# A fused decoder layer on eight cores: rounding constants and LayerNorm sums change engines, and the written order of all five queues is replaced

## The chip, the cores and the metric

One Trainium2 chip, eight NeuronCores, one program on all of them. The batch of 64 sequences is cut into eight shares of eight; the cores exchange nothing. The metric is device microseconds of the slowest core. Engine names: PE is TensorE's matmul stream, PEld its weight loads, DVE is VectorE, ACT is ScalarE, POOL is GpSimd, SP is the queue that issues the DMAs.

## The reference

For every sequence (128 tokens of 256 features, float32):

```
x1 = x  + SelfAttention(LN(x))         # 16 heads of 16, causal, T5 relative bias, biases in qkv and proj
x2 = x1 + CrossAttention(LN(x1), ctx)  # padding mask over the 128 keys, queries masked too
y  = x2 + FFN(LN(x2))                  # gate/up 256 -> 704, SiLU(gate)*up, down 704 -> 256
LN(v) = (v - mean(v)) / sqrt(var(v) + 1e-5)
```

The three matrices of the FFN, and the activations that go into them, are quantised in blocks of 16 along the contraction: a block is divided by max|block|/6, each value is rounded to the grid 0, 0.5, 1, 1.5, 2, 3, 4, 6 (with its sign), and multiplied by the scale again. So a value below 2 is rounded to a multiple of 0.5, one up to 4 to a multiple of 1, and one above to a multiple of 2. Rounding to a multiple is done by adding a large constant c and subtracting it: the size of c sets the multiple, so c depends on the value.

## The kernel before, in words

Each core works on its eight sequences (batch b) in a software pipeline. Step t works on several of them at once: stage L (LayerNorm, q, k, v and row maxima of the self-attention) of batch t, stage A (scores, probabilities, values, projection, residual) of batch t-1, stage B (cross-attention) of batch t-2, C (its projection, residual, LayerNorm and quantisation) of t-3, D (gate and up) of t-4, E (down and store) of t-5. Thirteen steps, 0 to 12; L ends with step 7, so steps 5 to 7 carry all stages and the last steps ever fewer. Name and step stand together below: C_residual(9) is that piece in step 9, of batch 6.

Nothing is scheduled at run time. Every engine's block ends with a list of calls in program order (SP's is its list of DMAs), and the engines meet by semaphores alone. So a call that waits holds up everything behind it on its engine. Which of the two PSUM banks "work0" and "work1" a use takes is written in a string, USES, in the order of use.

Exact products are made of 16-bit halves: ACT writes the leading half of a PSUM result (`take`, `take_q`, `take_v`), DVE the rest (`rest`, `rest_q`, `rest_v`). Probabilities: ACT exponentiates a group of four heads (`exps`), ACT copies the leading half (`leading_probs`), POOL subtracts (`probabilities_lo`, the remainders of the POOL list), PE multiplies by v (`values_..`).

What the change touches:

- LayerNorm A (after the self-attention) and C (after the cross-attention), one each per batch. `add_to_residual` (L1367, DVE) adds the projection to the residual; `moments` (L1291, L1293) are two more DVE instructions, statistics of 256 values and their aggregation; `rsqrt_of_variance` (POOL, L376 to L394) makes the negated mean, the reciprocal root and their product from [128,1] operands; A is normalised by ACT (`normalise`, L668) and transposed by PE (B_yT), C by DVE inside `quantise_x` (L1374).
- The rounding constant. For h (128x704 per batch, batches 0 to 6) and for the four weight batches GATE, UP (128x1280), TAILS (64x512) and DOWN (128x1408): ACT writes |v|*ROUND (`magnitude`, L673), DVE takes the maximum with ROUND (`round_limit`, L1245; h_constants and batch_constant in the DVE list), then three passes y+c, y-c, times the scale (`round_units`, `round_batch`; parts 0, 1, 2), for h all on POOL, for the weights on POOL (L417, L420, L423) or DVE (L1275). The last batch's h goes another way (`round_negated`), which stays.
- The weight preparation in steps 0 to 3: 7 MB of loads issued by SP in a written order, the splitting of the attention weights (`weight_leading` on ACT, `weight_remainder` on POOL), quantisation of the FFN weights, and nine pieces of their transposition (`transpose_piece` on PE, `take_piece`, `piece_remainders`).

Of the kernel before, what the change touches and what calls it, by code (L numbers as in the profile page):

```python
# [30 lines left out]
P = 128  # L31
# [37 lines left out]
USES = ("L.xnT.0.1 A.ctxT.1.0 L.v.0.1 L.q.0.1 L.k.0.0 L.xnT.1.1 B.k.2.0 L.mT.0.1 B.v.2.0 A.ctxT.2.0 L.k.1.1 L.q.1.0 "  # L69
# [12 lines left out]
        "E.hT1.10.1 E.down.10.0 C.xqT.10.1 E.hT0.11.1 E.hT1.11.0 E.down.11.0 E.hT0.12.1 E.hT1.12.0 E.down.12.1").split()  # L82
# [34 lines left out]
def decoder_layer(nc, x, ctx, mask, wqk_a, wv_a, wp_a, bqk_a, bv_a, bp_a, table, wqk_b, wv_b, wp_b,  # L117
# [12 lines left out]
    with ExitStack() as stack:  # L130
# [66 lines left out]
        stats = {s: sb(f"stats_{s}", [P, 6]) for s in "LAC"}  # L197
        mv = {s: sb(f"mv_{s}", [P, 2]) for s in "LAC"}
        veps = {s: sb(f"veps_{s}", [P, 1]) for s in "LAC"}
        rstd = {s: sb(f"rstd_{s}", [P, 1]) for s in "LAC"}  # L200
        nmean = {s: sb(f"nmean_{s}", [P, 1]) for s in "LA"}
# [2481 lines left out]
```

## Time and profile before

| | us |
|---|---|
| median of 3 runs (lowest, highest) | 296.34 (294.94, 297.29) |
| the profiled execution | 293.48 |
| its span on the slowest core (core 3), first to last instruction | 291.4 |
| spans of the eight cores | 286.9 to 291.4 |
| busy in that span: PE / DVE / POOL / ACT | 244.7 / 225.8 / 182.1 / 166.6 |
| read by DMA | 7.25 MB, nearly all before 37 us |

The page's strip of the span in 40 slices of 7.3 us shows the busy tenths of each engine and the clock granted to TensorE:

```profile
PE   0794787867999999898999999999998988884655
DVE  2788998997578759986986788689788778658591
ACT  4884663664975766666756664676366742712130
POOL 5516959689755764867359757856766872860600
PEclk9997578979999999999999999999999999686997
DMA  5899400000000000000000000000000000000000
```

A digit is tenths of the slice. Three stretches can be told apart: the filling of the pipeline and the weight preparation (to about 73 us), the full pipeline (to about 235 us), and the emptying.

### The profile page before, as it was taken

Reading aid. Unit: us, or ns where it says so; the run is one execution under the profiler, and the core shown is the slowest. Engines: PE = TensorE matmul, PEld = TensorE weight load, DVE = VectorE, ACT = ScalarE, POOL = GpSimd, SP = SyncE. Lnnn points to the kernel's source line nnn. Section 1 sums busy time; section 2 is a strip of 40 time slices with the busy share of each in tenths; the row PEclk is TensorE's granted clock in tenths of the full one; section 3 lists DMA queues with packets and bytes.
Section 4 is the critical chain, followed back from the end, with each engine's and each line's share of the span. In section 5 each row is a group of like instructions: output and inputs, shape, how many; then the busy total and the mean of one; then the engine's idle time right before and its main releaser. Section 6 shows DMA issues by size and latency. Waiting matters only on the chain.

```text
span 291.4 us, 7766 instructions; the slowest of 8 cores (286.9 to 291.4 us)
## 1 busy us (share of the span) xinstructions
PE 244.7 (84%) x3082; PEld 165.5 (57%) x3082; DVE 225.8 (77%) x477; ACT 166.6 (57%) x361; POOL 182.1 (62%) x227
## 2 busy tenths in 40 slices
PE   0794787867999999898999999999998988884655
PEld 0562455565587666665766776667666755343233
DVE  2788998997578759986986788689788778658591
ACT  4884663664975766666756664676366742712130
POOL 5516959689755764867359757856766872860600
PEclk9997578979999999999999999999999999686997
DMA  5899400000000000000000000000000000000000
GB/s 100 208 294 253 147 0 3 3 0 2 0 2 2 2 3 3 2 0 2 2 18 6 1 3 20 0 2 2 20 2 1 20 2 1 2 18 0 18 17 19
DMA packets 8632, 8.78 MB, mean 30 GB/s; under 512 B 979, under 2 KB 7700, under 8 KB 8598
## 3 DMA queue, kind: packets, MB, share of 16 engines
q1 hardware_dynamic: 8598, 8.30, 10.3%
q8 instruction: 24, 0.39, 0.6%
q14 instruction: 10, 0.08, 0.1%
HBM read 7.25 MB, written 1.05 MB: 28 GB/s over the span
## 4 chain that ended last, share of the span: by engine, by line
PE 59%; DVE 18%; POOL 7%; ACT 4%; DMA 4%; issue 4%; SPq 2%; POOLq 0%; DVEq 0%
PE gu L1972 8%; PE work L1870 6%; PE scoreT L1935 6%; PE work L1882 6%; PE pv L1950 5%; PE work L1991 5%; PE score L1895 4%; DMA raw_qk_B<-wqk_b 4%; PE work L1858 3%; POOL probs_lo L438 3%; PE scoreT L1928 3%; PE score L1904 3%; DVE negmax_B L1336 2%; PE scoreT L1917 2%; PE scoreT L1918 2%
## 5 line engine op out<-in xcount | busy, mean ns | idle before, releaser
L438 POOL TENSOR_TENSOR probs_lo<-probs,probs_hi 128x512 f16<-128x512 f32 x64 | 76.9, 1212 | 33.6 <-ACT probs_hi L732 33.5
L725 ACT ACTIVATE probs<-scoreT 128x512 f32<-128x512 f32 x64 | 36.3, 594 | 18.2 <-PE scoreT L1935 17.9
L732 ACT ACTIVATE probs_hi<-probs 128x512 f16<-128x512 f32 x64 | 39.0, 629 | 0.4
L1972 PE MATMUL gu<-wgu,xqT 128*128 128x512 f16 (+1 forms) x114 | 27.1, 376 | 0.5 <-DVE xqT L1300 0.5
L1991 PE MATMUL work<-wd,hqT 128*128 128x256 f16 (+1 forms) x144 | 21.2, 305 | 6.7 <-DVE hqT L1300 6.7
L1991 PEld LDWEIGHTS work<-wd,hqT 128*128 128x128 f16 (+1 forms) x144 | 14.2, 107 | 12.8 <-DVE hqT L1300 5.7
L1336 DVE TENSOR_REDUCE negmax_B<-score 128x8 bf16<-128x1024 f32 x16 | 19.5, 1218 | 2.0 <-PE score L1904 1.6
L1336 DVE TENSOR_REDUCE negmax_A<-score 128x8 bf16<-128x1024 f32 x16 | 19.5, 1221 | 1.6 <-PE score L1904 1.5
L401 POOL TENSOR_TENSOR xqy<-xqy,xc 128x256 f32<-128x256 f32 x7 | 5.1, 725 | 23.5 <-DVE xc L1254 23.5
L401 POOL TENSOR_TENSOR mlp<-mlp 128x704 f32<-128x704 f32 x7 | 11.7, 1673 | 12.3 <-DVE mlp L1245 12.3
L1870 PE MATMUL work<-xnT_A,split_qk_A 128*128 128x128 f16 x192 | 16.8, 241 | 0.0
L1972 PEld LDWEIGHTS gu<-wgu,xqT 128*128 128x128 f16 x114 | 10.9, 100 | 10.2 <-DVE xqT L1300 1.1
L688 ACT ACTIVATE hqT<-work 128x256 f16<-128x256 f32 (+1 forms) x16 | 7.6, 489 | 13.1 <-PE work L1981 13.0
L1870 PEld LDWEIGHTS work<-xnT_A,split_qk_A 128*128 128x128 f16 x192 | 14.4, 110 | 0.5 <-issue 0.3
L1950 PEld LDWEIGHTS pv<-vaug_B,probs_hi 128*128 128x128 f16 x256 | 12.2, 97 | 3.6 <-issue 1.5
L1935 PE MATMUL scoreT<-qm_A,khl_A 32*128 32x256 f16 x192 | 14.2, 283 | 0.0
L1917 PE MATMUL scoreT<-biasT,ident 128*128 128x512 f16 x32 | 13.2, 411 | 0.7 <-ACT probs L725 0.7
L1950 PE MATMUL pv<-vaug_A,probs_hi 128*128 128x17 f16 x256 | 12.9, 171 | 0.9 <-POOL probs_lo L438 0.8
L1950 PEld LDWEIGHTS pv<-vaug_A,probs_hi 128*128 128x128 f16 x256 | 11.7, 97 | 3.4 <-POOL probs_lo L438 1.9
L1895 PE MATMUL score<-bias_q,identb 128*128 128x512 bf16 x32 | 10.2, 403 | 3.8 <-DVE negmax_A L1336 3.8
L1935 PE MATMUL scoreT<-qm_B,khl_B 32*128 32x256 f16 x192 | 13.4, 271 | 0.0
L1950 PE MATMUL pv<-vaug_B,probs_hi 128*128 128x17 f16 x256 | 13.1, 171 | 0.3 <-POOL probs_lo L438 0.2
(249 smaller groups left out, 713.8 us busy)
## 6 DMA issues: line engine op xcount, KB each, us to landing
out<-outt SPq DMA_DIRECT2D x8, 128.0 KB, 1.7
ctxt<-ctx SPq DMA_DIRECT2D x1, 896.0 KB, 9.8
xt<-x SPq DMA_DIRECT2D x1, 768.0 KB, 14.4
mlp<-w_down SPq DMA_DIRECT2D x1, 704.0 KB, 7.4
mlp<-w_gate SPq DMA_DIRECT2D x1, 640.0 KB, 9.8
mlp<-w_up SPq DMA_DIRECT2D x1, 640.0 KB, 12.7
raw_qk_A<-wqk_a SPq DMA_DIRECT2D x1, 512.0 KB, 5.9
raw_qk_B<-wqk_b SPq DMA_DIRECT2D x1, 512.0 KB, 11.5
```

The lines of the kernel that those rows point to most:

```text
L438: nc.gpsimd.tensor_tensor(probs_lo[:, u % 4, :], probs[:, u % 4, :], probs_hi[:, u % 4, :], ALU.subtract).then_inc(sem("probs_lo"), 1)
L725: nc.scalar.activation(probs[:, u % 4, :], scoreT[u % 2][:, :], ACT.Exp).then_inc(sem("probs"), 1)
L732: nc.scalar.activation(probs_hi[:, u % 4, :], probs[:, u % 4, :], ACT.Copy).then_inc(sem("probs_hi"), 1)
L1336: nc.vector.tensor_reduce(negmax[OF[s]][:, p:p + 2, 0:HB], scores[:, :].rearrange("p (b h t) -> p b h t", b=2, h=HB), AX_X, ALU.max, negat ...
L1870: last = nc.tensor.matmul(bank[:, c * P:(c + 1) * P], split[OF[s], "qk"][:, wx, k, cols], src[:, sx, k, :], start=(s != "L" and k == 0 and ...
L1882: last = nc.tensor.matmul(bank[:, 0:D], src[:, sx, k, :], w[:, wx, k, :], start=(bias is None and k == 0 and wx + sx == 0), stop=(k == KT ...
L1895: nc.tensor.matmul(score[p % 2][:, :].rearrange("p (h t) -> p h t", h=HB), identb[:, :], mask_rhs, start=True, stop=False)
L1917: nc.tensor.matmul(bank[:, :], ident16[:, :], biasT[:, 0, HB * p:HB * (p + 1), :], start=True, stop=False)
L1935: last = nc.tensor.matmul(scoreT[p % 2][:, 2 * c * P:2 * (c + 1) * P], khl[s][rows, kp, c, :], qm[s][rows, :, qp, c, :], start=False, stop ...
L1950: last = nc.tensor.matmul(pv[:, head * VW:(head + 1) * VW], pr[:, u % 4, h * P:(h + 1) * P], vaug[s][:, vx, head, :], start=(px + vx == 0) ...
L1972: last = nc.tensor.matmul(bank[:, 0:2 * (c1 - c0)].rearrange("p (a f) -> p a f", a=2), xqT[:, sx, k, :], wgu[:, wx, k, :, c0:c1], start=(k ...
L1991: last = nc.tensor.matmul(bank[:, 0:D], hqT[0:w, sx, k, :], wd[0:w, wx, k, :], start=(k == 0 and wx + sx == 0), stop=(k == FT - 1 and (wx, ...
```

## The change

Four things change together.

1. The constant c of h and of the weights comes from two ACT passes: a square, scaled, then a copy with a bias, written as bfloat16 into the low halves of the same words (`coarse`). DVE's maximum goes. The three passes y+c, y-c, times scale read c through that strided bfloat16 view.
2. LayerNorm A and C: the residual's own DVE instruction also puts out the row sums (`accum_out`), POOL makes the negated mean of them (`negated_mean`), ACT makes the sum of squared deviations (`sum_of_squares`, a Square with bias and accumulator output), and POOL goes on from there with a variance that is D times as large; the factor sqrt(D) is put back where the transposed result is taken. The statistics pair goes. LayerNorm L is as before.
3. Weight passes move from POOL to DVE: GATE 2, UP 0, TAILS 1, TAILS 2, DOWN 2.
4. The lists of all five queues, and USES, are written anew.

```diff
+FLAT = 2.0 ** 23 * 2 / 3
+SQUARE = (2.0 ** 23 / (3 * 2.1 ** 2)) ** 0.5
+ROWS = D ** 0.5
+        def coarse(c):
+            return c.bitcast(BF16).rearrange("p (n x) -> p n x", x=2)[:, :, 0]
 # SP, order of the loads (before -> after)
-x0 ident wv_a table wqk_a x1 ctx0 consts wp_a w_gate wqk_b w_up x mask row w_down wv_b tails ctx wp_b
+ident x0 wv_a table wqk_a x1 consts wp_a ctx0 w_gate wqk_b tails x w_up row wv_b wp_b w_down mask ctx
 # POOL
+            def negated_mean(t, s, use):
+                pool.wait_ge(sem(f"work{work_of(t, use)}_free"), work_used(t, use) + 1)
+                nc.gpsimd.tensor_tensor(nmean[s][:, :], total[s][:, :], minus_share[:, :], ALU.mult).then_inc(sem(f"{s}_nmean"), 1)
             def rsqrt_of_variance(s, b):
+                else:
+                    pool.wait_ge(sem(f"{s}_squares"), b + 1)
+                    nc.gpsimd.tensor_tensor(veps[s][:, :], squares[s][:, :], eps_d[:, :], ALU.add).then_inc(sem(f"{s}_veps"), 1)
-                round_units("hq", b, hh[b % 2], hc, hq, hscale, part)
+                round_units("hq", b, hh[b % 2], coarse(hc), hq, hscale, part)
 # ACT
+            def sum_of_squares(s, b, src):
+                act.wait_ge(sem(f"{s}_nmean"), b + 1)
+                nc.scalar.activation(squared[:, :], src, ACT.Square, bias=nmean[s][:, 0:1], accum_out=squares[s][:, 0:1])\
+                    .then_inc(sem(f"{s}_squares"), 1)
+            def constant_of_square(name, n, v, c):
+                act.wait_ge(sem(f"{name}_y"), n + 1)
+                nc.scalar.activation(c, v, ACT.Square, scale=SQUARE).then_inc(sem(f"{name}_abs"), 1)
+                act.wait_ge(sem(f"{name}_abs"), n + 1)
+                nc.scalar.activation(coarse(c), c, ACT.Copy, bias=FLAT).then_inc(sem(f"{name}_c"), 1)
 # DVE
-            def round_limit(name, n, c):
-                dve.wait_ge(sem(f"{name}_abs"), n + 1)
-                nc.vector.tensor_scalar(c, c, ROUND, None, ALU.max).then_inc(sem(f"{name}_c"), 1)
             def add_to_residual(...)
-                nc.vector.scalar_tensor_tensor(dst, work[n][:, 0:D], 1.0 / WS, residual, ALU.mult, ALU.add)...
+                nc.vector.scalar_tensor_tensor(dst, work[n][:, 0:D], 1.0 / WS, residual, ALU.mult, ALU.add,
+                                               accum_out=total[s][:, 0:1]).then_inc(sem(f"work{n}_free"), 1)
             def A_residual(t), C_residual(t)
-                moments(...)
 # DVE list, steps 0 to 2: after batch_to_units(GATE)
-L_k(0) L_q(0) batch_constant(GATE) round_batch(GATE, 0) maxima_L01(0) B_k(2) bp_once L_xnT(1) maxima_L23(0) L_moments(2) batch_to_units(UP) prepare_masks piece_remainders(0)
+L_q(0) L_k(0) L_moments(2) maxima_L01(0) round_batch(GATE, 0) L_xnT(1) bp_once maxima_L23(0) B_k(2) batch_to_units(UP) prepare_masks round_batch(GATE, 2)
 # PE list, steps 1 and 2
-L_mT(0) scores_A01(1) transpose_piece(0) B_v(2) open_scores_A23(1) scores_A23(1) transpose_piece(1) values_A0(1) A_ctxT(2) values_A1(1)
+L_mT(0) scores_A01(1) B_v(2) A_ctxT(2) open_scores_A23(1) scores_A23(1) open_maxima_L01(1) values_A0(1) transpose_piece(0)
 # ACT list, step 2
-L_mT(1) take_piece(2) normalise_L(3) exps_A0(2) exps_A1(2) leading_A0(2) leading_A1(2) magnitude_batch(DOWN) exps_A2(2) take_piece(3) leading_A2(2) L_q(2) normalise_A(1)
+take_piece(2) exps_A0(2) normalise_L(3) exps_A1(2) leading_A0(2) leading_A1(2) magnitude_batch(DOWN) sqA_once(1) take_piece(3) L_q(2) exps_A2(2) normalise_A(1)
 # PE list, steps 9 and 10
-C_proj(9) maxima_B01(9) D_gate_up_2(9) E_hT0(9) E_hT1(9) open_maxima_B23(9) maxima_B23(9) E_down(9) B_mT(9) scores_B01(9) open_scores_B23(9) C_xqT(9) scores_B23(9) D_gate_up_0(10) values_B0(9) values_B1(9) D_gate_up_1(10) values_B2(10) values_B3(10) D_gate_up_2(10) C_attT(10) C_proj(10)
+C_proj(9) maxima_B01(9) E_hT0(9) open_maxima_B23(9) maxima_B23(9) E_hT1(9) D_gate_up_2(9) B_mT(9) open_scores_B01(9) scores_B01(9) E_down(9) open_scores_B23(9) scores_B23(9) C_xqT(9) values_B0(9) values_B1(9) D_gate_up_0(10) values_B2(10) D_gate_up_1(10) values_B3(10) C_attT(10) D_gate_up_2(10) C_proj(10)
 # POOL list, steps 9 and 10
-remainder_B0(9) remainder_B1(9) round_h_0(10) remainder_B2(9) remainder_B3(9) round_h_1(10) round_h_2(10) rsqrt_C(10)
+remainder_B2(9) remainder_B3(9) round_h_0(10) round_h_1(10) round_h_2(10) nmC_once(10) rsqrt_C(10)
```

(The lists stand here in short form; the middle steps change order in the same way.)

## Rows read from the trace of the kernel before

**Rows 1.** Windows from start to end; columns: length, each engine's busy (count), granted clock, DMA

```profile
0.00:22.00 22.00, 12.25 (x194) 8.71 (x194) 13.25 (x32) 15.20 (x26) 9.35 (x29) 1.00 0.79 201
22.00:40.00 18.00, 11.65 (x94) 6.89 (x95) 16.52 (x23) 9.35 (x18) 12.31 (x9) 0.62 0.56 159
22.00:73.00 51.00, 37.09 (x405) 25.39 (x405) 45.89 (x71) 28.30 (x57) 40.97 (x36) 0.80 0.20 58
73.00:235.60 162.60, 157.18 (x2199) 109.84 (x2198) 129.07 (x290) 106.51 (x242) 109.36 (x143) 1.00 0.02 5
235.60:291.40 55.80, 38.21 (x288) 21.58 (x285) 37.57 (x86) 16.60 (x38) 22.38 (x20) 0.85 0.03 10
```

**Rows 2.** Groups by line, DVE; after the bar: busy us, mean ns

```profile
L1245 DVE TENSOR_SCALAR mlp<-mlp 128x704 f32<-128x704 f32 x7 | 3.9, 554 | 0.5 <-ACT mlp L673 0.5
L1245 DVE TENSOR_SCALAR wc<-wc 128x1280 f32<-128x1280 f32 (+2 forms) x4 | 4.9, 1232 | 0.0
L1291 DVE BATCH_NORM_STATS2 stats_C<-raw_qk_B 128x6 f32<-128x256 f32 x8 | 3.4, 428 | 0.3
L1293 DVE BATCH_NORM_AGGREGATE mv_C<-stats_C 128x2 f32<-128x6 f32 x8 | 1.5, 182 | 0.3
L1275 DVE TENSOR_TENSOR mlp<-mlp,wc 128x1280 f32<-128x1280 f32 (+2 forms) x3 | 4.7, 1578 | 0.0
L1232 DVE SCALAR_TENSOR_TENSOR mlp<-mlp,winv 128x1280 f32<-128x1280 f32 (+2 forms) x4 | 5.8, 1455 | 0.1
```

**Rows 3.** Groups by line, POOL

```profile
L417 POOL TENSOR_TENSOR mlp<-mlp,wc 128x1280 f32<-128x1280 f32 x1 | 2.9, 2902 | 0.0
L420 POOL TENSOR_TENSOR mlp<-mlp,wc 64x512 f32<-64x512 f32 x1 | 1.3, 1265 | 0.0
L423 POOL TENSOR_TENSOR mlp<-mlp,wscale 128x1280 f32<-128x1280 f32 (+2 forms) x4 | 8.4, 2093 | 0.2
L378 POOL TENSOR_TENSOR nmean_A<-mv_A,minus_one 128x1 f32<-128x1 f32 x8 | 1.5, 188 | 0.0
L438 POOL TENSOR_TENSOR probs_lo<-probs,probs_hi 128x512 f16<-128x512 f32 x64 | 76.9, 1212 | 33.6 <-ACT probs_hi L732 33.5
```

**Rows 4.** Groups by line, ACT

```profile
L673 ACT ACTIVATE mlp<-mlp 128x704 f32<-128x704 f32 x7 | 5.5, 786 | 3.0 <-DVE mlp L1232 2.9
L673 ACT ACTIVATE wc<-mlp 128x1280 f32<-128x1280 f32 (+2 forms) x4 | 4.5, 1129 | 0.2 <-DVE mlp L1232 0.2
L673 ACT ACTIVATE xc<-xqy 128x256 f32<-128x256 f32 x1 | 0.4, 416 | 1.5 <-DVE xqy L1232 1.5
L668 ACT ACTIVATE xn<-raw_qk_A,nmr_A,rseen 128x256 f32<-128x256 f32 x8 | 4.8, 600 | 2.6 <-POOL nmr_A L394 2.6
L709 ACT ACTIVATE mT_A<-work 128x128 bf16<-128x128 bf16 x8 | 2.2, 277 | 4.3 <-PE work L1958 4.3
```

**Rows 5.** Timeline of DVE (start us, length us), three of step 0 and one of step 9

```profile
23.66 1.43 DVE L1245 TENSOR_SCALAR wc<-wc 128x1280 f32<-128x1280 f32 x1
25.12 1.49 DVE L1275 TENSOR_TENSOR mlp<-mlp,wc 128x1280 f32<-128x1280 f32 x1
26.53 1.22 DVE L1336 TENSOR_REDUCE negmax_A<-score 128x8 bf16<-128x1024 f32 x1
...
244.39 0.40 DVE L1374 TENSOR_SCALAR xqy<-raw_qk_B,mv_C,rstd_C 128x256 f32<-128x256 f32 x1
```

**Rows 6.** Timeline of PE: B_yT(2), E_down(9), D_gate_up_2(10); idle before and releaser in brackets

```profile
62.23 0.47 PE L1858 MATMUL work<-ident,xn 128*128 128x128 f32 x2 [2.30 <-ACT xn L668]
...
243.49 2.23 PE L1991 MATMUL work<-wd,hqT 128*128 128x256 f16 x18 [0.69 <-DVE hqT L1300]
...
257.73 1.14 PE L1972 MATMUL score<-wgu,xqT 128*128 128x384 f16 x6
```

**Rows 7.** The large ctx load: its issue on SP's queue; size and time to landing

```profile
23.99 0.57 SPq L346 DMA_DIRECT2D ctxt<-ctx  x1
...
ctxt<-ctx SPq DMA_DIRECT2D x1, 896.0 KB, 9.8
```

More of the change, by code:

```diff
@@ L412, in round_batch @@
             def round_batch(b, part):
[L414 removed]
+                y, c, rows, width = mlp[b][:, :], coarse(wc[b % 2][0:BATCH_ROWS[b], 0:BATCH_COLS[b]]), BATCH_ROWS[b], BATCH_COLS[b]
                 if part == 0:
@@ L1579, in _ @@
             batch_to_units(GATE)
+            L_q(0)
             L_k(0)
-            L_q(0)
-            batch_constant(GATE)
+            L_moments(2)
+            maxima_L01(0)
             round_batch(GATE, 0)
-            maxima_L01(0)
+            L_xnT(1)
+            bp_once()
+            maxima_L23(0)
             B_k(2)
-            bp_once()
-            L_xnT(1)
-            maxima_L23(0)
-            L_moments(2)
             batch_to_units(UP)
             prepare_masks()
+            round_batch(GATE, 2)
+            B_v(2)
+            batch_to_units(TAILS)
+            A_ctxT(2)
             piece_remainders(0)
-            B_v(2)
-            batch_constant(UP)
-            batch_to_units(TAILS)
-            piece_remainders(1)
-            A_ctxT(2)
+            round_batch(UP, 0)
             L_k(1)
+            L_q(1)
+            divide_A(1)
             L_moments(3)
-            batch_constant(TAILS)
-            divide_A(1)
-            L_q(1)
             L_v(1)
@@ L1609, in _ @@
             piece_remainders(2)
+            L_xnT(2)
             round_batch(TAILS, 0)
             A_residual(1)
+            round_batch(TAILS, 1)
+            round_batch(TAILS, 2)
             piece_remainders(3)
-            batch_constant(DOWN)
             L_q(2)
@@ L1627, in _ @@
             maxima_L01(2)
+            L_xnT(3)
             piece_remainders(5)
+            round_batch(DOWN, 2)
+            maxima_L23(2)
             L_moments(5)
-            maxima_L23(2)
-            L_xnT(3)
             B_yT(3)
@@ L1634, in _ @@
             B_k(3)
+            B_q(3)
             divide_B(3)
             B_v(3)
-            B_q(3)
+            maxima_B01(3)
+            C_attT(3)
             piece_remainders(7)
-            C_attT(3)
-            maxima_B01(3)
             C_residual(3)
+            A_ctxT(3)
+            maxima_B23(3)
             L_q(3)
-            maxima_B23(3)
-            A_ctxT(3)
             L_k(3)
+            C_quantise(3)
             divide_A(3)
             maxima_L01(3)
-            C_quantise(3)
             A_attT(3)
+            L_v(3)
+            A_residual(3)
             maxima_L23(3)
-            A_residual(3)
             piece_remainders(8)
-            L_v(3)
+            B_k(4)
             C_xqT(3)
+            B_yT(4)
             L_moments(6)
-            B_k(4)
-            B_yT(4)
+            L_xnT(4)
             divide_B(4)
-            L_xnT(4)
+            B_q(4)
             D_gated_0(4)
+            maxima_B01(4)
             C_attT(4)
-            B_q(4)
+            C_residual(4)
             D_gated_1(4)
-            maxima_B01(4)
-            C_residual(4)
+            maxima_B23(4)
+            L_k(4)
             B_v(4)
-            maxima_B23(4)
             C_quantise(4)
             L_q(4)
+            divide_A(4)
             D_gated_2(4)
-            L_k(4)
-            divide_A(4)
+            L_v(4)
             A_ctxT(4)
-            L_v(4)
             maxima_L01(4)
@@ L1781, in _ @@
             E_hT1(8)
+            A_ctxT(8)
             maxima_B23(8)
-            A_ctxT(8)
             E_hT0(8)
@@ L1808, in _ @@
             h_units(9)
+            E_store(9)
             C_xqT(9)
-            h_constants(9)
+            divide_B(10)
             D_gated_0(10)
-            E_store(9)
-            divide_B(10)
+            C_attT(10)
             D_gated_1(10)
-            C_attT(10)
+            C_residual(10)
             D_gated_2(10)
-            C_residual(10)
             E_hT1(10)
@@ L2625, in _ @@
             D_gate_up_1(11)
+            D_gate_up_2(11)
             E_hT0(11)
-            D_gate_up_2(11)
             E_hT1(11)
```

909 lines of the change are left out of this document (467 added, 442 removed), and 24 rows, old and new, of the table USES.

## The prediction, made before the changed kernel ran

> **What bounds the kernel now.** I read the windows by stage first, then the groups by line of the three elementwise engines, then the timelines where a stretch begins or ends. [rows 1] give PE's busy time in each stretch, and idle time is the rest. Full pipeline (73 to 235.6 us): 157.2 of 162.6 us busy at full clock, so at most 5.4 us can come out of it without less PE work, and the change takes no PE work away. Filling (22 to 73 us): PE 37.1 of 51.0, DVE 45.9; DVE is the fullest engine and PE waits. From 22 to 40 us, besides, the granted clock is 0.62. Emptying (235.6 to 291.4 us): PE 38.2 of 55.8, DVE 37.6; neither is full, and the time is a chain that goes from engine to engine. So PE bounds the middle, DVE mostly the beginning, latency the end. The first 22 us are set by loads and the bias table, and nothing that the change does is aimed there.
>
> **The parts, by engine.** *DVE loses* the maximum of the constant, 7 x 0.554 us for h and 4.9 us for the four weight batches, and 16 pairs of statistics at 0.428 + 0.182 us, 9.8 us [rows 2]: 18.6 us. *DVE gains* five weight passes: UP 0 and TAILS 1 are of the kind of the three additions (1.58 us on average), GATE 2, TAILS 2 and DOWN 2 have the shapes of the scaling pass (1.46 us on average) [rows 2]: 2 x 1.58 + 3 x 1.46 = 7.5 us. The accumulator output of 16 residuals is not in the trace. Its lower bound is nothing; its upper bound is the nearest tiny DVE instruction, the aggregation at 0.18 us, 2.9 us in all. I take half, 1.5. Net: about -9.6 us of 225.8.
>
> The statistic that comes out of a pass already paid for looks free in the listing. The Trainium skill (VectorE: DVE Perf Modes, section "Two Vector instructions with no wait between them") says that an instruction that also writes out its accumulator counts as two, the second being the read of it; no run so far shows one. By that the 2.9 would be nearer than 0, and DVE's net -8.2.
>
> *POOL loses* UP 0 (2.9), TAILS 1 (1.27) and three of the four scaling passes (3 x 2.09) [rows 3], 10.5 us, all in the filling; it gains a negated mean for C, 8 x 0.19 = 1.5 us (A had one already), and two memsets. Reading c with a stride of four bytes may cost or save; the rows bracket it: the remainder that reads float16 takes 1.21 us for 512 [rows 3], 2.36 ns per element, and the 1280-wide addition in float32 2.90, 2.27 ns. I take no change; POOL is idle for more than 50 us between 73 and 235.6 us [rows 1], which hides a tenth either way.
>
> *ACT gains* a second pass per constant, at the price of the first: 7 x 0.786 + 4.5 = 10.0 us [rows 4], and 16 squares of 256 columns: between 0.42 (a pass without [128,1] operands) and 0.60 us (with two), plus an accumulator output between nothing and 0.28 (its shortest pass) [rows 4]. I take 0.65, 10.4 us in all. ACT goes from 166.6 to about 187 us. In the full pipeline it is at 106.5 of 162.6 [rows 1] and gets some 12, so still the loosest engine there with POOL; that is the cover of this part. Without it (ACT in front of PE's next scores), those 12 us are what could come out.
>
> By row the maximum costs less on DVE (0.554 us) than the copy on ACT (0.786) [rows 2, 4]: the seven and four together 8.8 against 10.0 us. The Trainium skill (ScalarE: Activation LUTs, section "Rules for kernel authors") says just this, that max, add and multiply belong on VectorE and not on ScalarE. By the rule alone the exchange loses 1.2 us; by the windows the engine that is paid from has the time. No term below uses the rule.
>
> **On the path: beginning, -1.5 us.** Before, the first reduction of the maxima starts at 26.53 us, behind GATE's maximum (1.43) and addition (1.49) [rows 5]. Now the maximum is gone and the addition stands behind the reduction, with L_moments(2) (0.61, the statistics pair) put in front: 1.43 + 1.49 - 0.61 = 2.3 us earlier. Later in the filling the maxima of UP and TAILS go and GATE 2 and UP 0 come (-2 x 1.23 + 1.46 + 1.58 = +0.6), the moments inserted early are saved later (-0.6). So DVE reaches A_residual(1) some 2.3 us earlier. From there B_yT(2) hangs on LayerNorm A(1), where PE stood idle 2.30 us [rows 6]. The new LayerNorm takes away 0.61 and the order of POOL's mean (0.19), and adds POOL's mean, a square of 0.42 to 0.88 and two hand-overs: 0.1 to 0.6 us longer. Also sqA_once(1) stands behind DOWN's constant on ACT, whose second pass (at most 1.4 us, of the 4.5 for all) can hold it. 2.3 - 0.35 - half of 1.4 = 1.25; POOL's relief in the same stretch (10.5 us off 41.0 [rows 1]) I count as a quarter of a microsecond: 1.5. Bounds: -2.5 (ACT holds nothing) to +0.5.
>
> A stall is put in: A_ctxT(2) now stands in PE's list ahead of open_scores_A23(1), and the large ctx load is the last of the queue. Before, it was issued at 23.99 and landed 9.8 us later, 33.8 us [rows 7]; with the bytes in front of it the same or more it comes no earlier now. PE gets there at about 32: GATE 0 done near 26.6 [rows 5], GATE 1 on POOL 2.9, the remainder of wv_b 1.2 (the shape of a probability remainder) [rows 3], B_v(2) 1.2 (six matmuls of the width of E_down's 18 in 2.23 us [rows 6], at the clock of 0.62). So PE and all behind it wait nearly 2 us. It is free as long as DVE, which has the UP, mask, GATE 2 and TAILS passes (over 10 us) to do in that time, is what divide_A(1) waits for; I charge nothing and keep up to 2 us as the upper bound above. The mask load, put behind w_down, lands under that same cover. The ident load ahead of x0 shifts the first LayerNorm by about half a microsecond, while PE waits for the bias table anyway.
>
> **Middle, -1.4 us.** DVE falls from 129.1 to about 119 of 162.6 us (five maxima and 13 pairs, 10.7, less accumulators), so it answers sooner; ACT answers later. I give the change a quarter of the 5.4 us of idle time; bounds 0 to -4.
>
> **End, -1.7 us.** E_down(9), 2.23 us of PE, stood between the last row maxima and their transposition; it now comes behind scores_B01(9), and C_attT(10) comes ahead of D_gate_up_2(10), 1.14 us [rows 6]: 3.4 us less ahead of the last cross-attention. I count half, since the feed-forward of the same steps (POOL's three passes over h, the transposed xq) sets the meeting point at C_proj(10) too. The longer LayerNorm C is covered there: in both lists two reductions of maxima, 1.22 us each, stand on DVE between C_residual(9) and C_quantise(9), which began at 244.39 [rows 5]. The h constant at that end leaves DVE, but DVE's next piece waits for ACT: nothing. Bounds 0 to -2.5.
>
> Sum: -1.5 - 1.4 - 1.7 = -4.6 us. The profiled execution took 293.48 (span 291.4 and 2.1 around it) and would take 288.9; the median of the runs stands 2.9 above it, 296.34, so the forecast is 291.7.
>
> **Rivals.** *More than that:* if PE gets its work of 22 to 40 us without the gaps, the clock may stay up; 11.65 us busy at 0.62 [rows 1] are 7.2 at full, 4.4 less: 287.3. For it: DVE's order is freer there. Against: the ctx stall lies in the same stretch. *Spread out:* only the end gains; the filling meets the ctx stall and ACT's second pass, and the idle time of the middle stays, being spread over many short waits: 296.34 - 1.7 = 294.6. For it: the middle is 97% PE. *Slower:* ACT becomes the place where PE waits. At every LayerNorm ACT now stands at the head of its queue until POOL has made the mean, and POOL may be inside a remainder of 1.21 us [rows 3]; behind the square stand exponentials, and behind those PE's score banks. If 8 of the 16 such waits come through in full, +9.7 us: 296.34 - 4.6 + 9.7 = 301.4; from 4 on the gain is gone. For it: 20 us more on an in-order queue. Against: the ACT idle time in the middle, 56 us [rows 1]. *It does not do what it says* (a statistic costing as much as the pair it replaces): DVE's gain is then only the maxima, 8.8 less 7.5; that ends in "spread out" and has its chance there.
>
> **How the numbers follow.** Forecast 0.45, more 0.13, spread out 0.26, slower 0.16. About 1% (3.0 us) is what a measurement of this kernel can tell from no change. The forecast (287 to 293.5 with its bounds) lies under 293.4 but for 0.02; so faster 0.43 + 0.13 = 0.56, same 0.26 + 0.02 = 0.28, slower 0.16. Range 287 to 298: it leaves out most of "slower" and a little of "more".
>
> **What would show it.** Right: no DVE maximum at L1245, DVE near 216 us busy, ACT near 187, POOL near 173; the first negmax_A near 24.3 us; B_yT(2) near 60.7; the stretch up to the last stage shorter by little; C_proj(10) 1 to 2 us nearer to its E_down(9). Wrong: an idle time of PE released by ACT's probabilities or `xn` many times in the middle; a ctx wait of over 3 us with everything behind it late; a square with its accumulator over 0.9 us; POOL's 1280-wide passes longer than 2.9 us.

## The result, and the profile after

The changed kernel takes 292.06 us in the median of 4 runs (291.24 to 293.23), against 296.11 us for the kernel before (294.94 to 297.29, 4 runs): a ratio of 0.986, 95% interval 0.982 to 0.9901, so 4.1 us less. The forecast was 291.7 us. The two profiled executions say less than the medians: 293.48 us before and 293.23 after (the slowest of the four). Executions of one kernel differ by where TensorE's clock falls, and the profile of before was one of its quick ones; the experiments therefore carry more than the pair of profiles. All ratios leave out runs in a second, slower state, in which the cores of a die show a lower clock (7 of the 12 runs of e3_ln_undone, 3 of the 12 of e2_order_only).

| | forecast | profile after (core 5) |
|---|---|---|
| DVE busy | 216 | 212.7 |
| ACT busy | 187 | 185.5 |
| POOL busy | 173 | 171.8 |

The windows by stage of the kernel after, to be read beside [rows 1] (columns: stretch, its length, then busy time and number of instructions of PE, PEld, DVE, ACT and POOL, granted clock, DMA share, GB/s):

```profile
22.00:40.00 18.00, 12.37 (x105) 6.73 (x105) 16.08 (x23) 12.55 (x20) 9.04 (x9) 0.72 0.50 154
22.00:73.00 51.00, 39.05 (x436) 26.36 (x435) 44.45 (x69) 35.23 (x68) 32.98 (x36) 0.83 0.18 56
73.00:235.60 162.60, 158.43 (x2196) 109.78 (x2194) 121.83 (x279) 118.65 (x273) 111.47 (x148) 1.00 0.02 5
235.60:290.30 54.70, 38.77 (x262) 21.37 (x261) 32.87 (x75) 17.17 (x38) 19.07 (x20) 0.74 0.03 10
```

PE runs more matmuls in the filling than before (436 for 405) and fewer in the last stretch (262 for 288), so work comes earlier. The last stretch is as busy as before with less work (38.8 us, 38.2 before), for its clock is 0.74 (0.85 before); the second level of the clock, 1.2 of 2.4 GHz, is in force for half of it.

Where the time goes is read best from marks. This table has the start of five DVE instructions, as a mean over the eight cores of each profile:

| us | before | after | difference |
|---|---|---|---|
| first negmax_A | 26.0 | 23.6 | -2.4 |
| A_residual(1) | 57.8 | 56.2 | -1.6 |
| C_residual(3) | 87.0 | 85.7 | -1.3 |
| C_residual(9) | 238.5 | 234.8 | -3.7 |
| last C_quantise | 264.2 | 260.7 | -3.5 |
| last store of a result to SBUF | 286.1 | 285.0 | -1.1 |

The beginning gives 1.3 us and the middle 2.4. The last stage gives 2.4 back in this pair of executions: from C_residual(10) to the end of the span it takes 28.3 to 30.5 us on the cores before and 29.6 to 34.0 after, longest where the clock stays down. Two cores of the same execution of the kernel after, from 262 us to the end (same columns; core 3 first, then core 5):

```profile
262.00:292.00 30.00, 14.86 (x76) 8.05 (x73) 13.14 (x31) 5.97 (x13) 4.73 (x3) 0.80 0.04 14
...
262.00:292.00 30.00, 20.33 (x82) 10.52 (x79) 13.92 (x35) 6.20 (x13) 4.72 (x3) 0.56 0.04 13
```

The timeline of PE at the end of the same two cores, E_down(10), E_down(11) and E_down(12) (start, duration, then in brackets the idle time before and what ended it):

```profile
259.94 3.66 PE L2044 MATMUL work<-wd,hqT 128*128 128x256 f16 x18 [3.94 <-DVE hqT L1368]
272.94 3.00 PE L2044 MATMUL work<-wd,hqT 128*128 128x256 f16 x18 [3.26 <-DVE hqT L1368]
278.64 3.34 PE L2044 MATMUL work<-wd,hqT 128*128 128x256 f16 x18 [0.48 <-DVE hqT L1368]
...
261.32 3.35 PE L2044 MATMUL work<-wd,hqT 128*128 128x256 f16 x18 [3.94 <-DVE hqT L1368]
276.90 4.11 PE L2044 MATMUL work<-wd,hqT 128*128 128x256 f16 x18 [3.10 <-DVE hqT L1368]
283.55 4.11 PE L2044 MATMUL work<-wd,hqT 128*128 128x256 f16 x18 [1.08 <-DVE hqT L1368]
```

The first three are core 3, the others core 5. The same 18 matmuls took 2.23 us at full clock [rows 6]. Core 5 ends 5.6 us behind core 3 (spans 290.3 and 284.7); some 2 us of that it was behind already at C_residual(9).

### The profile page after: what moved, and what is told of

Read it like the earlier page. It is cut to its first block, busy times and chain, and to the rows that moved or that the text cites. A ratio compares the mean times of both kernels' runs of the same rounds, so it can differ in the third digit from the quotient of the medians.

```text
span 290.3 us, 7792 instructions; the slowest of 8 cores (284.7 to 290.3 us)
## 1 busy us (share of the span) xinstructions
PE 248.5 (86%) x3082; PEld 166.4 (57%) x3082; DVE 212.7 (73%) x455; ACT 185.5 (64%) x404; POOL 171.8 (59%) x232
## 4 chain that ended last, share of the span: by engine, by line
PE 61%; DVE 9%; POOL 7%; ACT 6%; SPq 6%; DMA 5%; issue 4%; POOLq 0%; ACTq 0%; DVEq 0%
PE gu L2025 7%; PE scoreT L1988 6%; PE work L1923 6%; PE work L1935 6%; PE pv L2003 5%; PE work L2044 5%; DMA ctxt<-ctx 5%; PE score L1948 4%; PE work L1911 4%; PE scoreT L1981 3%; POOL probs_lo L463 2%; PE score L1957 2%; PE scoreT L1973 2%; PE scoreT L1970 2%; PE scoreT L1971 2%
## 5 line engine op out<-in xcount | busy, mean ns | idle before, releaser
L779 ACT ACTIVATE probs<-scoreT 128x512 f32<-128x512 f32 x64 | 36.5, 594 | 16.2 <-PE scoreT L1988 16.0
L2044 PE MATMUL work<-wd,hqT 128*128 128x256 f16 (+1 forms) x144 | 22.7, 318 | 8.1 <-DVE hqT L1368 8.1
L2044 PEld LDWEIGHTS work<-wd,hqT 128*128 128x128 f16 (+1 forms) x144 | 14.8, 110 | 14.7 <-issue 5.8
L426 POOL TENSOR_TENSOR mlp<-mlp 128x704 f32<-128x704 f32 x7 | 11.7, 1670 | 8.3 <-ACT mlp L723 8.3
L2003 PEld LDWEIGHTS pv<-vaug_A,probs_hi 128*128 128x128 f16 x256 | 12.4, 97 | 3.8 <-issue 1.2
L1988 PE MATMUL scoreT<-qm_A,khl_A 32*128 32x256 f16 x192 | 14.4, 286 | 0.0
L742 ACT ACTIVATE hqT<-work 128x512 f16<-128x512 f32 (+1 forms) x16 | 7.4, 488 | 10.7 <-PE work L2034 10.6
L1970 PE MATMUL scoreT<-biasT,ident 128*128 128x512 f16 x32 | 13.2, 411 | 1.1 <-ACT probs L779 1.1
L2003 PE MATMUL pv<-vaug_A,probs_hi 128*128 128x17 f16 x256 | 13.1, 172 | 0.6 <-POOL probs_lo L463 0.6
L426 POOL TENSOR_TENSOR xqy<-xqy,xc 128x256 f32<-128x256 f32 x7 | 5.1, 727 | 13.7 <-DVE xc L1325 13.7
L1971 PE MATMUL scoreT<-biasT,ident 128*128 128x512 f16 x32 | 13.1, 410 | 0.0
L1988 PE MATMUL scoreT<-qm_B,khl_B 32*128 32x256 f16 x192 | 13.1, 268 | 0.0
## 6 DMA issues: line engine op xcount, KB each, us to landing
ctxt<-ctx SPq DMA_DIRECT2D x1, 896.0 KB, 13.7
raw_qk_B<-wqk_b SPq DMA_DIRECT2D x1, 512.0 KB, 10.3
```

The lines of the kernel that those rows point to most:

```text
L779: nc.scalar.activation(probs[:, u % 4, :], scoreT[u % 2][:, :], ACT.Exp).then_inc(sem("probs"), 1)
L1970: nc.tensor.matmul(bank[:, :], ident16[:, :], biasT[:, 0, HB * p:HB * (p + 1), :], start=True, stop=False)
L1971: nc.tensor.matmul(bank[:, :], ident16[:, :], biasT[:, 1, HB * p:HB * (p + 1), :], start=False, stop=False)
L1988: last = nc.tensor.matmul(scoreT[p % 2][:, 2 * c * P:2 * (c + 1) * P], khl[s][rows, kp, c, :], qm[s][rows, :, qp, c, :], start=False, stop ...
L2003: last = nc.tensor.matmul(pv[:, head * VW:(head + 1) * VW], pr[:, u % 4, h * P:(h + 1) * P], vaug[s][:, vx, head, :], start=(px + vx == 0) ...
L2044: last = nc.tensor.matmul(bank[:, 0:D], hqT[0:w, sx, k, :], wd[0:w, wx, k, :], start=(k == 0 and wx + sx == 0), stop=(k == FT - 1 and (wx, ...
```

## Experiments: the order and the two parts

Two things changed the kernel's arithmetic (the constants, the LayerNorm sums) and one its order, so the first question is which of them pays. Six runs and the two kernels make a full table of them. In the old order, means and squares had to be put somewhere: a mean stands one item ahead of its rsqrt, a square behind whatever the mean itself still needs from ScalarE; nothing was tuned there. The weight passes that moved to VectorE (item 3 of the change) go with the new lists in all six runs; what they are worth without the rest of the order was not run apart.

**e1_parts_only**, **e7_const_in_old**, **e8_ln_in_old**: the lists, queues and banks of before, with both parts or one of them.

```
+nmA_once(3)                         # GpSimd, old order: one item ahead of the rsqrt, e1 and e8
 remainder_B1(3)
 rsqrt_A(3)
...
 leading_A3(4)                       # ScalarE, old order
+sqC_once(4)                         # e1 and e8
...
-h_constants(4)                      # VectorE: limit gone in e1 and e7
```

> The new arithmetic (LayerNorm sums in the residual pass and squares on ScalarE, rounding constants by two ScalarE passes) in the old order: queues, lists, banks and the split of the weight passes are the kernel before's; a mean stands one item ahead of its rsqrt on GpSimd, a square about three items ahead of its normalise (A) or five behind the attention's piece (C) on ScalarE. Theory T (order brings the beginning, relief of VectorE the middle): first negmax_A and A_residual(1) where they were (26.0 and 57.8, within 0.7 us), the middle some 1 to 2.5 us shorter, so 294 to 295.5. Rival O (the order is the whole gain, and the lists belong to the parts): 296 or more, up to 298, as ScalarE's longer constants and squares sit where the old list has no room. Rival P (the parts are the whole gain): 292 to 292.5.

> The old order with the new rounding constants alone (two ScalarE passes, no limit on VectorE; LayerNorm by the statistics pair). If the constants are what the old lists have no room for: above 305 of the 319 us of both parts. If LayerNorm's in-order waits are: 294 to 299.

> The old order with the new LayerNorm alone (accumulator, mean on GpSimd one item ahead of the rsqrt, square on ScalarE; rounding constants with the limit on VectorE). If the in-order waits of GpSimd for the residual and of ScalarE for the mean make the 23 us of both parts in the old order: above 305. If the constants do: 295 to 299.

**e2_order_only**, **e3_ln_undone**, **e4_const_undone**: the new lists, queues and banks with neither part, or without one of them. The limit stands ahead of the first rounding pass of each weight batch, and for h where VectorE's list had room.

```
-nmA_once(1) ... sqC_once(10)                        # e2, e3
+moments("A", t - 1, x1[:, (t - 1) % 4, :])          # e2, e3
+batch_constant(GATE)  ;  +h_constants(4)            # e2, e4, VectorE
-constant_of_square(...)  ;  +magnitude(...)         # e2, e4, ScalarE
```

> The old arithmetic in the new order: queues, lists, banks and the split of the weight passes are the changed kernel's, the statistics pair and the limit of the rounding constants are on VectorE as before (the limit ahead of each first rounding pass, or where VectorE's list has room). Theory T: A_residual(1) near 56.2 to 57 as in the changed kernel, but VectorE's busy time near 222 us, so the middle's gain is missing: 294.5 to 296. Rival O: 292 to 293. Rival P: 296 or more.

> The changed kernel with the statistics pair of LayerNorm A and C back on VectorE (no accumulator, no square, no mean on GpSimd; lists otherwise the same). If the LayerNorm part carries the middle: 293.5 to 294.5 (16 pairs of about 0.7 us on VectorE, ScalarE 11 us less busy). If the constants carry it: 292, no change. If squares on ScalarE were a burden: below 291.

> The changed kernel with the rounding constants of weights and h by magnitude on ScalarE and a limit on VectorE, as before; LayerNorm stays changed. If the constants carry the middle: 293.5 to 295 (some 11 us more on VectorE, 13 us less on ScalarE). If LayerNorm carries it: 292. If the two ScalarE passes were a burden on the path of h: below 291.

Ratio to the kernel before with its interval, and the difference that it makes of 296.3 us:

| | neither part | constants | LayerNorm | both |
|---|---|---|---|---|
| old order | before | 1.0169 (1.0141 to 1.0197): +5.0 | 1.0491 (1.0445 to 1.0537): +14.5 | 1.078 (1.0738 to 1.0823): +23.1 |
| new order | 1.0115 (1.0077 to 1.0153): +3.4 | 0.9963 (0.9917 to 1.0009): -1.1 | 1.0016 (0.9983 to 1.005): +0.5 | 0.986 (0.982 to 0.9901): -4.1 |

All three theories of the expectations fall. T priced the order and the parts as separate gains, but neither gains anything alone: the order alone costs 3.4 us, the parts alone 23.1. In the new order the two parts add up: the constants are worth 4.5 us (3.4 to -1.1) and 4.6 us (0.5 to -4.1), LayerNorm 2.9 and 3.0. By the intervals each of these four differences in the new order is known to some 1.5 to 1.8 us. In the old order the same two parts cost 5.0 and 14.5 us. The sign of a part is set by the lists around it. By the ratios e3 and e4 end at 295.2 and 296.8 us, above the dearest forecast of either (294.5 and 295): both parts carry the gain, not one. e7 (301.2 us) lies between its two theories; e8 (310.4) is above the 305 that its theory of in-order waits named.

The marks show where each part pays (means over the cores of one profile each, us; that of before is a quick one):

| | A_residual(2) starts | from there to C_residual(9) | from there to the end of the span |
|---|---|---|---|
| before | 71.3 | 167.2 | 50.5 |
| e7, old order, constants | 72.5 | 168.5 | 56.4 |
| e8, old order, LayerNorm | 73.3 | 178.5 | 52.7 |
| e2, new order, neither | 74.8 | 170.0 | 50.1 |
| e4, new order, LayerNorm | 75.1 | 166.2 | 50.7 |
| after, new order, both | 70.0 | 164.9 | 52.8 |

In the new lists LayerNorm takes 3.8 us off the middle, and the constants take 5 us off the filling and 1.3 off the middle. In the old lists LayerNorm loses its time in the middle and the constants theirs at the end; the latter was not followed further.

What the LayerNorm part does in the old lists shows in the waits of e8_ln_in_old on POOL and ACT (engine, what waits and its line, what for; then us in total, times, longest):

```profile
POOL nmean_A L391 <- DVE raw_qk_A L1447: 10.2, 5, 3.6
POOL nmean_C L391 <- DVE raw_qk_B L1447: 4.0, 3, 2.5
...
ACT squared L712 <- POOL nmean_C L391: 4.2, 5, 1.4
ACT squared L712 <- POOL nmean_A L391: 2.4, 4, 1.3
```

and the same in the kernel after:

```profile
POOL nmean_A L392 <- DVE raw_qk_A L1435: 5.4, 5, 2.3
POOL nmean_C L392 <- DVE raw_qk_B L1435: 4.9, 4, 2.3
...
ACT squared L708 <- POOL nmean_A L392: 0.8, 1, 0.8
ACT squared L708 <- POOL nmean_C L392: 0.3, 1, 0.3
```

The mean waits for the residual at the head of POOL's queue, with remainders of probabilities behind it that PE needs, and the square waits for the mean on ACT, with exponentials behind it. POOL stood 14.2 us for the mean's residual in e8 and 10.3 in the kernel after, ACT 6.6 and 1.1 us for the mean. That these waits make the whole 14.5 us is argued, not shown: POOL's and ACT's share were not run apart, and another place in the old lists might cost less.

## Experiments: the end and the clock

**e5_warm** and **e6_warm_before** put 30 matmuls that nobody reads where PE waits at the end, in the kernel after and in the kernel before.

```
+def keep_busy(n):
+    pe.wait_ge(sem("gu_free"), NCH * (N - 2) + 1)
+    for _ in range(n):
+        nc.tensor.matmul(gu[:, :], ident16[:, :], biasT[:, 0, 0:HB, :], start=True, stop=True)
+keep_busy(15)   # ahead of E_down(10)
+keep_busy(3)    # ahead of D_gate_up_0(11)
+keep_busy(12)   # ahead of E_down(11)
```

> The changed kernel with 30 matmuls (128x512, f16) whose result nobody reads, put into TensorE's queue where it waits for VectorE at the end: 15 ahead of E_down(10), 3 ahead of D_gate_up_0(11), 12 ahead of E_down(11). Theory C (after the wait of 3.9 us ahead of E_down(10) the granted clock falls to half, and this gives the saved time back): the stretch from the last C_quantise to the end falls from 24.3 to 21 to 22.5 us, the granted clock of that stretch rises on every core, the final down goes from 3.3 to 4.1 to near 2.3 us; 289.5 to 291. Rival Q (the end is set by VectorE's and GpSimd's chain, the clock is by the way): 292 within half a us, with the clock up all the same. Rival B (the fillers stand in the way of the matmuls behind them): 292.5 to 294.

> The same 30 matmuls in the kernel before. Theory C: there the clock came back at some 270 us on every core in the profiled execution, so the gain is smaller, 295.3 to 296. If the changed kernel's loss has to do with its own lists and not with the clock, both kernels gain the same.

290.49 us (ratio 0.9802, 0.9774 to 0.9831) and 295.83 us (0.9981, 0.9959 to 1.0004): by the ratios 1.7 us below the kernel after, with intervals that just overlap, and 0.6 us or nothing below before. From the last C_quantise to the last store, the expectation's 24.3 us, it is 22.0 us in e5 (means over the cores), and from 262 us on the clock is 0.84 to 0.98, where it was 0.56 to 0.80 after. Theory C has its 290; only its 2.3 us for the final E_down came on two cores alone. No filler stood ahead of that one, and on six of eight cores it still took 3.5 to 3.85 us.

**e9_warm_more** covers the other waits of the last stretch as well.

```
+keep_busy(1, NCH * (N - 2))   # ahead of values_B1(9)
+keep_busy(4, NCH * (N - 2))   # ahead of D_gate_up_0(10)
+keep_busy(17), (5), (4), (15) # ahead of E_down(10), C_xqT(10), D_gate_up_0(11), E_down(11)
+keep_busy(3), (3), (2)        # ahead of E_hT0(12), E_hT1(12), E_down(12)
```

These are 54; the expectation counts 52.

> The changed kernel with 52 unread matmuls: those of e5_warm (17 ahead of E_down(10), 4 ahead of D_gate_up_0(11), 15 ahead of E_down(11)), 1 ahead of values_B1(9) and 4 ahead of D_gate_up_0(10), where the clock falls at 247 us, 5 ahead of C_xqT(10), and 3, 3 and 2 ahead of E_hT0(12), E_hT1(12) and E_down(12). Theory C (the clock of the last stretch is what the waits ahead of it make it): the last E_down goes from 3.5 us at half clock to 2.3 us, D_gate_up_0(10) from 2.7 to 1.5 us, so 1 to 2 us below e5_warm: 288.5 to 289.5. Rival B (fillers stand in the way by now): 290.5 or more.

287.11 us (286.72 to 287.84), ratio 0.9694 (0.9658 to 0.973): 5.0 us below the kernel after and 9.1 below before, more than either theory gave. Core 5 of this run, the same window and the last two E_down:

```profile
262.00:292.00 30.00, 17.70 (x103) 9.23 (x101) 13.04 (x31) 6.10 (x13) 4.73 (x3) 0.95 0.04 14
...
272.89 2.23 PE L2044 MATMUL work<-wd,hqT 128*128 128x256 f16 x18
278.14 2.23 PE L2044 MATMUL work<-wd,hqT 128*128 128x256 f16 x18
```

0.56 became 0.95 and 4.11 us became 2.23, twice, and on the other seven cores both took 2.23 as well. PE runs more matmuls (103 for 82) and is done sooner. From C_residual(10) to the end of the span it takes 27.8 to 28.0 us on every core. In e6_warm_before, with the lists of before, it is 28.1 on the six cores whose clock is at 0.99 or more from 262 us on. So at full clock the last stages of the two kernels are equally long, and what the kernel after loses there (29.6 to 34.0 us) is clock.

**e10_x_first** turned the end of VectorE's list, on top of fillers fitted to it (the last h's constants also move to the buffer of the first weights, and pieces of step 11 change places on VectorE and ScalarE; not shown).

```
-E_hT1(10) h_units(10) E_hT0(10) C_quantise(10) rxl_once(10)
+E_hT1(10) E_hT0(10) C_quantise(10) rxl_once(10) h_units(10)
```

> The changed kernel with the end of VectorE's list turned: E_hT0(10), C_quantise(10) and the last x's rounding stand ahead of h_units(10), and the copies of h(10)'s transposes behind the last h's units; the last h's constants go to the buffer of the first weights; fillers placed as in e9_warm_more, fitted to the new waits. If the last x's chain sets the end (in the profile its C_quantise waits 2 us behind h_units(10) and E_hT0(10), with rstd_C done at 257.8 and C_quantise at 259.8): another 1 to 1.7 us below e9_warm_more. If h(10)'s rounding on GpSimd, now some 2 to 2.5 us later, sets it: e9_warm_more's time or up to 2 us more.

295.99 us (1.0002, 0.9975 to 1.0029): 9 us above e9. It does not answer its question, for ScalarE's list of step 10 was left as it was. Its timeline shows the fault:

```profile
265.42 0.79 ACT L721 ACTIVATE mlp<-mlp 128x704 f32<-128x704 f32 x1 [3.81 <-DVE mlp L1308]
...
267.09 0.35 ACT L742 ACTIVATE xqT<-work 128x256 f16<-128x256 f32 x1
```

The constant of h(10) waits 3.81 us for the units that VectorE now makes later, and the copy of the last x's transpose, ready on PE since 263.5, stands behind it. PE waited 3.6 us ahead of D_gate_up_0(11), and the clock fell to half (0.52 from 266 to 273 us).

**e11_pieces_back** undoes the two moves of PE that the prediction priced for the end.

```
+E_down(9)
 B_mT(9) ... scores_B01(9)
-E_down(9)
...
-C_attT(10)
 D_gate_up_2(10)
+C_attT(10)
```

> The changed kernel with E_down(9) back ahead of B_mT(9) and C_attT(10) back behind D_gate_up_2(10) on TensorE (ScalarE's C_attT(10) with it). The prediction priced these two moves at 1.7 us of gain. If they are worth that: 293.5 to 294. If they are worth nothing, as the unchanged distance of the last two C_residual suggests (21.0 and 21.2 us): 291.7 to 292.5.

295.27 us (0.9971, 0.9945 to 0.9997): 3.2 us above the kernel after and above both forecasts. The distance from C_residual(9) to C_residual(10) goes from 21.1 to 23.5 us (means over the cores); it was 20.9 before the change. This is not the old arrangement: D_gate_up_2(9) still stands ahead of B_mT(9), which it did not do before, so here both it and E_down(9) do. Part of the 3.2 us can be the clock besides: from 247 to 262 us it is 0.76 to 0.82 in e11, 0.73 to 0.89 in the kernel after.

**e12_dense** takes the form of ScalarE's second pass apart.

```
-nc.scalar.activation(coarse(c), c, ACT.Copy, bias=FLAT)
+nc.scalar.activation(narrow(c), c, ACT.Copy, bias=FLAT)   # h: bf16 packed; weights: f32 in place
```

> The changed kernel with other forms of ScalarE's second pass: h's constant is written as bf16 packed at the front of its buffer, the weights' constant stays f32 in place (so the weights' constant is not rounded to bf16, which changes the weights' rounding). The pass of 704 took 994 ns against 784 ns of the first pass, that of 1280 took 1634 against 1260. If the step of 4 bytes between bf16 outputs costs the difference: near 784 for h and 1260 for the weights. If bf16 output itself does: 994 for h, 1260 for the weights. If working in place does: 994 and 1634. GpSimd's rounding passes: 1670 ns for 704 in every case, if its operand's form does not matter.

Groups by line and shape of the kernel after (out<-in with shapes, count, then busy time and mean ns):

```profile
L723 ACT ACTIVATE mlp<-mlp 128x704 bf16<-128x704 f32 x7 | 7.0, 994 | 0.2
L721 ACT ACTIVATE mlp<-mlp 128x704 f32<-128x704 f32 x7 | 5.5, 784 | 0.2 <-DVE mlp L1308 0.2
L723 ACT ACTIVATE wc<-wc 128x1280 bf16<-128x1280 f32 x2 | 3.3, 1634 | 0.1
...
L426 POOL TENSOR_TENSOR mlp<-mlp 128x704 f32<-128x704 f32 x7 | 11.7, 1670 | 8.3 <-ACT mlp L723 8.3
...
L1343 DVE TENSOR_TENSOR mlp<-mlp,wc 128x1280 f32<-128x1280 f32 x2 | 3.7, 1832 | 0.6 <-ACT wc L723 0.6
```

and of e12_dense:

```profile
L725 ACT ACTIVATE mlp<-mlp 128x704 bf16<-128x704 f32 x7 | 5.5, 790 | 0.2
L725 ACT ACTIVATE wc<-wc 128x1280 f32<-128x1280 f32 x2 | 2.5, 1270 | 0.1
...
L428 POOL TENSOR_TENSOR mlp<-mlp 128x704 f32<-128x704 f32 x7 | 10.6, 1517 | 7.7 <-ACT mlp L725 7.7
...
L1345 DVE TENSOR_TENSOR mlp<-mlp,wc 128x1280 f32<-128x1280 f32 x2 | 3.0, 1502 | 0.2 <-ACT wc L725 0.2
```

On ACT neither bf16 nor working in place costs anything; the step of four bytes between the bf16 values does, 0.20 us per constant of h. Where DVE reads the weights' constant, stepped bf16 costs 0.33 us more than float32; packed bf16 was not run there, so the step is not told apart from the type. POOL reads packed bf16 even faster than the stepped form (1517 ns against 1670) and than float32 in the kernel before (1673). The expectation had POOL at 1670 in every case. The single execution took 290.86 us, just below the lowest run of the kernel after (291.24), and one execution does not tell the two apart.

## Why the prediction was right, and where it was not

**The busy times.** The maxima and pairs left DVE as counted. The accumulator, between nothing and 0.18 us and taken at half, is a row of its own now:

```profile
L1435 DVE DVE_READ_ACCUMULATOR raw_qk_A<-work,xt 128x1 f32 x8 | 0.7, 82 | 0.0
...
L708 ACT ACTIVATE squared<-raw_qk_A,nmean_A 128x256 f32<-128x256 f32 x8 | 4.0, 502 | 0.9 <-POOL nmean_A L392 0.8
L708 ACT ACTIVATION_READ_ACCUMULATOR squared<-raw_qk_A,nmean_A 128x1 f32 x8 | 1.5, 191 | 0.0
```

The eight reads of C have the same mean: 16 x 0.082 = 1.3 us, against 1.5, and part of each read lies under the end of its residual (timeline below). The Trainium skill (VectorE: DVE Perf Modes, section "Two Vector instructions with no wait between them") counts such an instruction as two, and the trace agrees: a second instruction stands in the list, at 82 ns. The square is 0.50 + 0.19 = 0.69 us, against 0.65. ACT's second passes were mis-sized: 12.8 us in all (7.0 for h, 5.8 for the weights), not 10.0, by the step of e12. With 11.1 us of squares that is 23.9 us where 20.4 were forecast. ACT's total came out near 187 all the same, by luck: busy time counts instructions that overlap once (185.5 us, where their lengths add to 211.9). "It does not do what it says" is out.

**The beginning, -1.5 us.** Measured -1.3 at C_residual(3), in one pair of profiles, by the steps named: the first negmax_A 2.4 us earlier (2.3 forecast), A_residual(1) 1.6. The hold of the square behind DOWN's second pass and the end of the stall of B_yT(2) are these rows of the four timelines (PE's wait for ctx was 1.12 us, "nearly 2" in the forecast):

```profile
56.50 0.41 DVE L1435 SCALAR_TENSOR_TENSOR raw_qk_A<-work,xt 128x256 f32<-128x256 f32 x1
56.84 0.07 DVE L1435 DVE_READ_ACCUMULATOR raw_qk_A<-work,xt 128x1 f32 x1
...
56.99 0.58 POOL L392 TENSOR_TENSOR nmean_A<-total_A,minus_share 128x1 f32<-128x1 f32 x1 [0.97 <-DVE raw_qk_A L1435]
...
56.60 1.78 ACT L723 ACTIVATE wc<-wc 128x1408 bf16<-128x1408 f32 x1
58.25 0.48 ACT L708 ACTIVATE squared<-raw_qk_A,nmean_A 128x256 f32<-128x256 f32 x1
...
60.17 0.63 PE L2086 MATMUL gu<-ident,mlp 128*128 128x128 f32 x4 [1.77 <-DVE wgu L1355]
61.33 0.63 PE L1911 MATMUL work<-ident,xn 128*128 128x128 f32 x2
```

The residual was done at 56.9 and POOL's mean at 57.57, and the square began at 58.25, right behind the second pass: 0.7 us held, as counted (half of 1.4), though the pass itself took 1.78. B_yT(2) comes at 61.33 (60.7 forecast, 62.23 in [rows 6]) and on this core no longer waits for `xn`; a wait of 1.77 us for a weight piece stands just ahead of it instead.

What no step had: in the old order the clock can fall here. In e6_warm_before, whose instructions are those of before until the last stage, four of eight cores ran at half clock from 66 to 78 us. On those four PE waited twice close together, 1.83 us ahead of B_yT(2) and 1.20 us right behind it, on the others once, 2.3 us; that the second wait is the cause is not shown. Two of its cores in the same window, core 1 first, then core 3 (columns as above):

```profile
64.50:78.00 13.50, 12.72 (x107) 8.05 (x106) 9.19 (x18) 4.74 (x11) 11.32 (x12) 0.52 0.01 1
...
64.50:78.00 13.50, 11.68 (x152) 7.28 (x150) 10.44 (x21) 8.84 (x21) 12.78 (x17) 1.00 0.00 1
```

A_residual(1) to A_residual(2) took 18.4 us on each of those four cores and 13.1 to 14.1 on the others; e8_ln_in_old has the 18.4 on two cores. No core of the shown profile of before has it (13.1 to 14.1), and none of the 48 cores in the six profiles that share the kernel after's beginning (13.2 to 14.4). So part of the gain in the medians is a loss of the kernel before that its shown profile lacks. The clocks of the other runs suggest that nearly every execution has it. The four cores have a mean clock of 0.924 to 0.930 and end at 292.8 to 293.9 us, and in each of the 12 runs of e6 the slowest core is one of 0.936 or less, at 292.8 or later. Of the 69 runs of the kernel before that were made beside the experiments, 65 have a core of 0.931 or less that ends at 292.8 us or later; the shown profile has none (0.935 to 0.952, 286.9 to 291.4 us). That would explain most of the 2.6 us between that profile and the median, but no trace of the kernel before itself shows it.

**The middle, -1.4 us.** Measured -2.4 (C_residual(3) to C_residual(9)), inside its bounds. From A_residual(2) to C_residual(9) it is 164.8 to 164.9 us in those six profiles, 167.2 and 167.7 in the two of the old kernel, so this part does not hang on one execution. The reason was too simple: "a freer DVE answers sooner" holds only in lists made for it, where the two parts take 5.1 us off this stretch (e2 to the kernel after) and the lists without them add 2.8. The same relief of DVE in the old lists costs time (e1, e7, e8).

**The end, -1.7 us.** Here the prediction failed twice, in the place and in the clock.

The place: E_down(9) left its place ahead of B_mT(9), but D_gate_up_2(9), 1.14 us, took it. B_mT(9) came 1.6 us earlier for the 2.23 counted (4.4 us behind C_residual(9), 6.05 before; this and what follows on six of the eight cores). Then that gain is lost: POOL now has remainder_B0(9) ahead of the last rounding pass of x. The last pass for x(9), before (core 3, with C_residual(9) at 239.61) and after, with the remainder ahead of it (core 5, at 235.69):

```profile
248.56 0.62 POOL L407 TENSOR_TENSOR xq<-xqy,xscale 128x256 f32<-128x256 f32 x1
...
244.21 1.15 POOL L463 TENSOR_TENSOR probs_lo<-probs,probs_hi 128x512 f16<-128x512 f32 x1
245.32 0.62 POOL L432 TENSOR_TENSOR xq<-xqy,xscale 128x256 f32<-128x256 f32 x1
```

So xq began 8.95 us behind C_residual(9) before and 9.63 after, C_xqT(9) came 0.7 us later (10.31 for 9.62) and D_gate_up_0(10) 1.0 later (12.84 for 11.82). On cores 2 and 3, where the clock fell right behind C_residual(9), it is 1.8 and 2.1. What C_attT(10) ahead of D_gate_up_2(10) saves is eaten by that: from C_residual(9) to C_residual(10) it is 20.5 us at the least before and 20.7 after. The prediction named this meeting point, and took it for half of the gain when it took all. Its sign came true all the same: C_proj(10) is 13.7 to 15.4 us from its E_down(9), 16.2 to 17.2 before, but only since E_down(9) itself comes at least 2.1 us later. In the new lists the two moves are needed, for taking them back costs 3.2 us (e11); over the old lists they gain nothing.

The clock: the prediction priced waits as idle time alone, and the wait of 3.9 us ahead of E_down(10) costs again in the matmuls behind it. Before, on core 3, it was this one:

```profile
265.94 4.11 PE L1991 MATMUL work<-wd,hqT 128*128 128x256 f16 x18 [4.03 <-DVE hqT L1300]
```

With fillers in it and in its like (e9) the last stage is 28 us, without 29.6 to 34.0. Why the clock stayed down longer behind this wait after the change than behind the same wait before (28.3 to 30.5 us) the runs do not show.

**The sum and the rivals.** -4.6 forecast, -4.1 measured, and that they are so close is in part luck. In the profiles the beginning and the middle give 3.7 (2.9 forecast) and the end takes 2.4 back where 1.7 more was forecast. The two profiled executions differ by 0.3 us in all; the rest of the 4.1 seems to lie in where the clock falls in other executions, in the loss of the old order above most of all, which no term had. "More" is out: the clock from 22 to 40 us, 0.62 and 0.72 in the two windows shown, is 0.65 before and 0.67 after as a mean over the cores. "Slower" is out for this order, at 1.1 us of ACT's waits for the mean, but its mechanism is real: with the LayerNorm part in the old lists it ended 14.5 us slower. "Spread out" is out by the middle.

## What to carry to other kernels

Where in-order queues are written out by hand, a part of a change has no price of its own: the same instruction moved to an idle engine was worth -3 or -4.6 us in lists made for it and +14.5 or +5 us in the old ones, where it was put in untuned, so move work and order together, and test them apart only to learn. Price a wait of TensorE near the end twice, as idle time and as half clock for the matmuls after it; unread matmuls in waits that exist anyway gave 5 us in the kernel after (54 of them), and 0.6 us or nothing in the kernel before (30, at fewer places). Copy a working order to every queue that it touches, or the one left behind (e10) eats the gain.

## What the runs showed of the hardware that was not expected

The granted clock is 1.00 in the full pipeline and goes to its half level in the filling and at the end, where PE waits, on two cores already behind waits of 0.56 us at most (236.6 and 238.5 us in the profile after, while core 0 had the same waits and kept its clock). Cores that run the same instructions have the half level for very different stretches: 0.80 and 0.56 from 262 us on in one execution, 18.4 and 13.1 us for one step in another. Reading out a [128,1] accumulator is an instruction of 82 ns on DVE and 191 ns on ACT, part of which lies under the end of the one before it. The step of four bytes between bf16 values costs 0.29 ns per element where ACT writes it (994 less 790, over 704). Where DVE reads stepped bf16 in place of float32 it costs 0.26 (1832 less 1502, over 1280).
